# The last two of eight expert pairs joined on TensorE by one-hot matrices, and the source counts taken in the first aggregation

## The chip, the cores and the metric

The kernel runs on one core of a Trainium2 chip. The metric is the device time of one execution in microseconds (us). The core has TensorE (matmul), VectorE (DVE), ScalarE (ACT), GpSimd (POOL) and SyncE (SP), which issues most of the transfers. The engines run their own instruction streams in order, and wait for each other by semaphores.

## The reference

Two graph layers over 1024 nodes with 512 features. Each is an aggregation over the graph and an attention mixer side by side, then a mixture of experts. What matters here, cut to its core (`deg`, softmaxes and the second layer's experts left out):

```python
# layer 0, aggregation: adjacency without counts, symmetric norm
norm @ (xn @ W.T + b)
# layer 0, experts: each of 16 experts picks the 64 tokens with its highest scores
scores, tok_idx = top_k(probs.T, 64)
h = gelu(einsum('ecd,edh->ech', xf[tok_idx], w1) + b1[:, None, :])
y = (einsum('ech,ehd->ecd', h, w2) + b2[:, None, :]) * scores[..., None]
routed = zeros_like(xf).at[tok_idx.reshape(-1)].add(y.reshape(-1, 512))
x = x + routed + gelu(xf @ sw1 + sb1) @ sw2 + sb2
# layer 1, aggregation: mean over the edges of a source
sums = segment_sum((xn @ wn)[dst], src, 1024)
counts = segment_sum(ones_like(src), src, 1024)
x = x + xn @ wc + sums / counts[:, None] + bias + mixer(xn)
```

A token can be picked by several experts or by none, so the rows of the experts are added into the tokens' rows.

## The kernel before, in words

Tokens lie in 8 tiles of 128 partitions by 512 features (`X`, `XN`). Float32 products are split into a rounded high part and a rest (`H_hi`, `H_lo`, `XT_hi`, `XT_lo`), and matmuls run on the rounded type. `PS` is the PSUM, 8 banks of 128 x 512. The order of the work is written out by hand, a block of code for each engine, with semaphores between them; `step`, `settle` and `count` are helpers for these. Inside a stage nothing is moved by a planner.

*First aggregation* (layer 0). `CT` holds the number of edges from each source (columns) to each target (partitions and tiles) as 128 x 8 x 1024 float32. `AT` is the adjacency made of it. For each token tile m TensorE runs 16 matmuls into bank 4 + m % 4 (L1089, L1091), and VectorE scales the bank and adds it to `X` (L1740, semaphore `gnn_done`). From m = 4 on, TensorE waits until the addition of tile m - 4 has freed the bank. Ahead of these additions VectorE splits `H`, the tokens (L1708) and the weights of the mixer (L1717). The stage after it (`channel_rows`, L1000) waits for the last addition.

*Expert stage* (layer 0). 16 experts are taken in 8 pairs, two times 64 rows on 128 partitions. For each pair GpSimd gathers the rows (`G0`), TensorE transposes them and computes the hidden layer and the rows out (`hidden`, `hidden_T`, `rows_out`, the last into bank 4 + p % 2, semaphore `ey_ready`). VectorE scales the rows by the scores into `Y0`, one of two buffers (L1873, `ey_done`), and GpSimd scatters them with addition into two accumulators in DRAM, the first expert of a pair into the first and the second into the second (L542, `scattered0`, `scattered1`). A scatter waits for the one before on its accumulator. The accumulators are filled beforehand with `X` and with the rows of the shared expert. SyncE loads the expert weights two experts per pair on `ey_ready`, then three megabyte-size weights for the next layer (L414 to L416) and a small row (L417). After the last scatter it reads both accumulators back into `X` and `XN`, in 8 transfers of 512 KB (L423).

*While the scatters end*, TensorE sums `CT` over the targets for the number of edges of each source (L1192, 64 matmuls with one column out), and VectorE takes the greatest count over `CT` (L1875), which GpSimd reduces over the partitions. The counts divide the sums of the second aggregation; the greatest chooses between two forms of it.

*Norm before layer 1* (`norm(2, ...)`). For each tile VectorE adds the two accumulators (`add_routed`, L1593), takes the statistics (L1558, L1560) and writes the normed tile (L1575). TensorE transposes it (L935), ScalarE evicts it, and TensorE multiplies it with the weights `wn` (`wn_rows`, L1402, 4 float32 matmuls). ScalarE and VectorE split the result (`round_rows`, `split_rows`). The transposes used banks 0 to 3 and `wn_rows` 4 to 7.

## Time and profile before

| | us |
|---|---|
| median of 3 runs | 835.88 |
| lowest, highest | 832.21, 837.18 |
| the profiled execution | 837.82 |
| its span | 835.9 |

| engine | busy us | share |
|---|---|---|
| TensorE, matmuls | 729.3 | 87% |
| TensorE, weight loads | 469.5 | 56% |
| VectorE | 406.8 | 49% |
| ScalarE | 290.1 | 35% |
| GpSimd | 153.6 | 18% |

The mean granted clock of TensorE was 0.932 of full speed. Of the chain of work that ended last, 65% is TensorE's, 17% transfers, 9% VectorE's; the largest transfers in it are the scatters into `acc_scratch` with 5%. The time of an execution is a little longer than its span, which runs from the first to the last instruction. Views of the profile name an instruction by its line and by what it writes and reads. Behind an instruction stands how long its engine was idle before it, and what ended that.

### The profile page before, as it was taken

The page shows a single profiled execution, that of the slowest core. Times are in us where ns is not written, and L with a number is a line of the kernel's source. Part 1 is how long each engine was busy: PE and PEld are TensorE (multiplying, and loading weights), DVE is VectorE, ACT ScalarE, POOL GpSimd, SP SyncE. Part 2 cuts the span into 40 slices and gives each one's busy share as a digit, 9 for nine tenths or more (in the row PEclk, how much of TensorE's full clock was granted, in tenths as well). Part 3 has the DMA queues.
Part 4 walks back from the last instruction along what each step waited for, and adds up shares of the span by engine and source line. Part 5 has one row for each costly group of instructions (what it writes and reads, how often), then busy time and mean ns, then how long its engine had stood idle before and what let it go on. Part 6 is the DMA issues. An engine that isn't in the chain of part 4 may idle for free.

```text
span 835.9 us, 12448 instructions
## 1 busy us (share of the span) xinstructions
PE 729.3 (87%) x3753; PEld 469.5 (56%) x3756; DVE 406.8 (49%) x928; ACT 290.1 (35%) x725; POOL 153.6 (18%) x153
## 2 busy tenths in 40 slices
PE   4799996999989999979899899998289799798685
PEld 3344442776966444674587788787255465354332
DVE  6687885712776611265526882433862112122137
ACT  3778784404533232502304633312023232121110
POOL 1012122000022043410300000000126444242010
PEclk9899999999997999859999999999589999899898
DMA  8300000000006889771100010003989999989653
GB/s 282 111 0 0 1 0 0 1 1 1 1 1 220 335 281 373 233 220 51 51 2 1 0 51 1 1 1 137 400 327 396 407 407 399 400 316 410 248 183 127
DMA packets 51155, 133.34 MB, mean 160 GB/s; under 512 B 9466, under 2 KB 10378, under 8 KB 51104
## 3 DMA queue, kind: packets, MB, share of 16 engines
q1 hardware_dynamic: 43984, 120.06, 37.9%
q0 software_dynamic: 7120, 12.61, 5.1%
q8 instruction: 31, 0.51, 0.3%
q14 instruction: 20, 0.16, 0.1%
HBM read 120.31 MB, written 20.97 MB: 169 GB/s over the span
## 4 chain that ended last, share of the span: by engine, by line
PE 65%; DMA 17%; DVE 9%; issue 3%; SPq 2%; ACT 2%; POOL 1%; DVEq 1%; POOLq 0%; ACTq 0%
PE PS L968 15%; DMA acc_scratch<-H,ic_pair 5%; PE PS L1000 5%; PE PS L935 5%; PE PS L1058 4%; DMA W<-in_L_ffn_W_dram 4%; PE PS L1060 4%; PE PS L1330 4%; PE PS L1402 3%; PE PS L1070 3%; PE PS L1389 3%; DMA CT<-in_L_ffn_W_dram 2%; PE PS L1211 2%; DMA later<-in_L_ffn_W_dram 2%; PE PS L1089 2%
## 5 line engine op out<-in xcount | busy, mean ns | idle before, releaser
L1678 DVE TENSOR_SCALAR XN<-iota_h,edge_c 128x1024 f16 x156 | 67.4, 493 | 19.5 <-PE PS L1060 16.5
L566 POOL DMA_INDIRECT XN<-tok_scratch,rows_i x31 | 32.0, 1031 | 222.7 <-DVE rows_i L2031 207.5
L935 PE MATMUL PS<-ident,XN 128*128 128x128 f32 x274 | 50.8, 314 | 23.9 <-DVE XN L1575 16.3
L935 PEld LDWEIGHTS PS<-ident,XN 128*128 128x128 f32 x274 | 39.4, 192 | 55.3 <-issue 46.1
L1058 PE MATMUL PS<-XN,B 128*128 x156 | 60.7, 389 | 6.4 <-DVE XN L1678 3.3
L1060 PE MATMUL PS<-XN,B 128*128 x156 | 60.7, 389 | 0.0
L1892 DVE COPY B<-PS 128x512 f32<-128x512 f32 x31 | 21.4, 691 | 74.5 <-PE PS L1389 46.9
L632 ACT ACTIVATE sd<-mv,epsc 128x1 f32<-128x1 f32 x40 | 11.6, 293 | 109.6 <-DVE mv L1560 78.7
L574 POOL DMA_INDIRECT chosen_scratch<-B,rows_i x31 | 31.2, 1008 | 88.9 <-DVE B L1892 77.1
L515 POOL TENSOR_TENSOR X<-X,BC 128x512 f32<-128x512 f32 x16 | 20.4, 1294 | 134.7 <-DVE XN L1575 134.7
L872 ACT ACTIVATE XN<-PS,BC 128x32 f32<-128x32 f32 (+1 forms) x88 | 17.6, 306 | 67.9 <-PE PS L935 67.9
L968 PE MATMUL PS<-W_hi,XT_hi 128*128 128x512 f32 x96 | 39.1, 408 | 2.2 <-DVE later L1949 2.2
L682 ACT ACTIVATE B<-iota_h,B 128x128 bf16<-128x128 f16 x117 | 38.4, 391 | 1.3
L968 PE MATMUL PS<-W_lo,XT_hi 128*128 128x512 f32 x96 | 37.6, 392 | 0.0
L968 PE MATMUL PS<-W_hi,XT_lo 128*128 128x512 f32 x96 | 37.4, 390 | 0.0
L691 ACT ACTIVATE B<-B,onescol 128x256 bf16 x78 | 32.2, 449 | 15.0 <-PE PS L1060 15.0
L1885 DVE COPY XN<-PS 128x256 f32<-128x256 f32 x19 | 8.1, 425 | 56.1 <-PE PS L1330 56.1
L823 ACT ACTIVATE XN<-PS 128x512 f32<-128x512 f32 x31 | 18.8, 606 | 46.7 <-PE PS L935 46.7
L1058 PEld LDWEIGHTS PS<-XN,B 128*128 x156 | 15.5, 99 | 33.2 <-issue 19.0
L1000 PE MATMUL PS<-XT_hi,W_lo 128*128 128x512 f32 x96 | 32.4, 390 | 0.9 <-issue 0.9
L1402 PE MATMUL PS<-W,XT 128*128 128x512 f32 x64 | 29.9, 613 | 0.0
L636 ACT ACTIVATE XT<-PS 128x512 f32<-128x512 f32 x32 | 18.7, 591 | 30.9 <-PE PS L935 30.8
(401 smaller groups left out, 1619.8 us busy)
## 6 DMA issues: line engine op xcount, KB each, us to landing
later<-in_L_ffn_W_dram SPq DMA_DIRECT2D x48, 512.0 KB, 10.6
W<-in_L_ffn_W_dram SPq DMA_DIRECT2D x42, 512.0 KB, 13.5
CT<-in_L_ffn_W_dram SPq DMA_DIRECT2D x40, 512.0 KB, 15.5
later<-in_L_ffn_w_dram SPq DMA_DIRECT2D x20, 512.0 KB, 8.2
W<-in_L_ffn_w_dram SPq DMA_DIRECT2D x12, 512.0 KB, 9.9
CT<-chosen_scratch SPq DMA_DIRECT2D x8, 512.0 KB, 7.7
W<-in_L_mix_w_qkv_dram SPq DMA_DIRECT2D x3, 1024.0 KB, 11.5
X<-in_x_dram SPq DMA_DIRECT2D x4, 512.0 KB, 5.5
```

The costliest lines, as they stand in the source:

```text
L566: pool.indirect_dma_start(G1[u], None, toks[1], bass.IndirectOffsetOnAxis(ap=rows_i[:, 0, c:c + 1], axis=0), bounds_check=N - 1, oob_is_er ...
L574: pool.indirect_dma_start(chosen_d, bass.IndirectOffsetOnAxis(ap=rows_i[:, 1, c:c + 1], axis=0), Y1[u], None, bounds_check=2 * N - 1, oob_ ...
L682: ins = act.activation(away[:, j, :], iota_h[:, m * P:(m + 1) * P], ACT.Abs, bias=minus_dst[:, j:j + 1])
L691: act.activation(onehot_d[:, slots, :], away[:, pair, :], ACT.Relu, bias=onescol[:, 0:1], scale=-1.0).then_inc(S("onehot_d_ready"), 1)
L935: return pe.transpose(PS[0:w, bank, c0:c0 + rows], in_, ident[0:rows, 0:rows])
L968: ins = pe.matmul(PS[:, base + m % 4, 0:width], left[:, m, :], right, start=(n == 0), stop=(n == len(pairs) - 1))
L1000: ins = pe.matmul(PS[:, base + i % 4, :], w, x, start=(j == 0), stop=(j == len(parts) - 1))
L1058: pe.matmul(banks[0], targets, onehot_s[:, slot, 0:512].rearrange("p a n -> p (a n)"), start=False, stop=True, skip_group_check=True)
L1060: ins = pe.matmul(banks[1], targets, onehot_s[:, slot, 512:1024].rearrange("p a n -> p (a n)"), start=False, stop=True, skip_group_check=True)
L1330: ins = pe.matmul(PS[lanes, 2 + slot, 0:HID], GT1[slot][:, k, lanes], EW1[n % R1][:, k, :], start=(k == 0), stop=(k == K - 1))
L1402: ins = pe.matmul(PS[:, 4 + m % 4, :], XT[:, k, m * P:(m + 1) * P], W[:, 3, k, :], start=(k == 0), stop=(k == K - 1))
L1678: ins = dve.tensor_scalar(onehot_s[:, ds((v & 1) * 4 + j, 1), :], iota_h[:, :], edge_c[:, 0, ds(group * 4 + j, 1)], None, ALU.is_equal)
```

## The change

Three things.

1. The rows of pairs 6 and 7 (`SENT` = 6 pairs are still scattered) stay on the chip. ScalarE scales a pair's rows from PSUM into a rounded high part, VectorE makes the rest. Two one-hot matrices (`slot_of_token`, slot by token, 128 x 1024) are made by VectorE before the pairs. TensorE multiplies them with the four parts into all 8 banks, one bank per token tile (`join`), and VectorE adds the bank to the tile after the accumulators (`rows_added`).
2. The 64 matmuls of the source counts after the experts are gone. In the first aggregation VectorE sums `CT` over its 8 tiles, for half of the sources at a time (`sum_sources`), and TensorE sums that over the partitions with 4 small matmuls each, before tiles 5 and 7. The reciprocal moves there too. The maximum over `CT` moves ahead of the first addition there, and GpSimd's part of it ahead of its bias additions.
3. In the norm the transposes have banks 0 and 1, and `wn_rows` goes round banks 2 to 7, each when its bank has been added.

```diff
@@ norm and banks @@
+        slot_of_token = [hiddenf[:, i * N:(i + 1) * N] for i in range(PAIRS - SENT)]
+        joined = [(hiddenf[:, 2816:3328], hiddenf[:, 3328:3840]), (tokensf[:, 0:D], tokensf[:, D:2 * D])]
+        source_sum = zero_f[:, :]
...
-            return (4, 5, 6) if n % 2 else (0, 1, 2, 3)
+            return (4, 5, 6) if n % 2 else (0, 1) if n == 2 else (0, 1, 2, 3)
+        H_BANK = [2 + m % 6 for m in range(T)]
@@ SyncE @@
-                sp.wait_ge(*count(f"scattered{b}", 16 * PAIRS))
+                sp.wait_ge(*count(f"scattered{b}", 16 * SENT))
@@ GpSimd @@
-            for p in range(PAIRS):
+            for p in range(SENT):
                 pool.wait_ge(*count("ey_done0", p + 1))
@@ ScalarE, pairs @@
+                if p >= SENT:
+                    act.wait_ge(*count("ey_ready0", p + 1))
+                    act.activation(joined[p - SENT][0], PS[:, 4 + p % 2, :], ACT.Copy, scale=sc_pair[:, p:p + 1]
+                                   ).then_inc(S("rows_scaled"), 1)
@@ TensorE, first aggregation @@
                 if m >= 4:
                     pe.wait_ge(*count("gnn_done0", m - 3))
+                if m in (5, 7):
+                    half = (m - 5) // 2
+                    pe.wait_ge(*count("degree_step", 5 + half))
+                    for j in range(4):
+                        ins = pe.matmul(PS[:, 3, 4 * half + j:4 * half + j + 1], source_sum[:, j * P:(j + 1) * P], onescol[:, :],
+                                        start=True, stop=True, skip_group_check=True)
+                    ins.then_inc(S("deg_ready"), 1)
@@ TensorE, after the pairs @@
-            edges_by_source(slice(0, T))
+            def join(m, p):
+                for i, part in enumerate(joined[p - SENT]):
+                    ins = pe.matmul(PS[:, m, :], slot_of_token[p - SENT][:, m * P:(m + 1) * P], part,
+                                    start=(p == SENT and i == 0), stop=(p == PAIRS - 1 and i == 1))
+                return ins
+            pe.wait_ge(*count("ey_done0", PAIRS - 1))
+            for m in range(T):
+                if m != 5:
+                    join(m, SENT)
+            pe.wait_ge(*count("ey_done0", PAIRS))
+            for m in range(T):
+                if m == 5:
+                    join(m, SENT)
+                join(m, SENT + 1).then_inc(S("shared_ready"), 1)
@@ TensorE, wn_rows @@
-                if m == 3:
-                    pe.wait_ge(*count("deg_done", 2))
-                if m >= 4:
-                    pe.wait_ge(*count("h_done1", m - 3))
+                if m < 6:
+                    pe.wait_ge(*count("rows_added", H_BANK[m] + 1))
+                else:
+                    pe.wait_ge(*count("h_done1", m - 5))
@@ VectorE, add_routed @@
+                dve.wait_ge(*count("shared_ready", T + m + 1))
+                dve.tensor_tensor(X[:, m, :], X[:, m, :], PS[:, m, :], ALU.add).then_inc(S("rows_added"), 1)
+                dve.wait_ge(*count("rows_added", m + 1))
@@ VectorE, first aggregation @@
             split_weights(WIN)
-            for m in range(T):
+            step(dve.tensor_reduce(most[:, 0:1], CT[:, :, :].rearrange("p a b -> p (a b)"), AX_X, ALU.max))
+            settle()
+            dve.engine_nop().then_inc(S("most_ready"), 1)
+            def sum_sources(half):
+                if half:
+                    dve.wait_ge(*count("deg_ready", T + 1))
+                dve.tensor_reduce(source_sum, CT[:, :, half * D:(half + 1) * D].rearrange("p k n -> p n k"), AX_X, ALU.add
+                                  ).then_inc(S("degree_step"), 1)
+            sum_sources(0)
+            for m in range(T):
+                if m == T - 1:
+                    dve.wait_ge(*count("deg_ready", T + 2))
+                    step(dve.reciprocal(rcnt[:, :], PS[:, 3, 0:T]))
                 dve.wait_ge(*count("gnn_ready0", m + 1))
                 dve.wait_ge(*count("x_biased0", m + 1))
                 dve.scalar_tensor_tensor(X[:, m, :], PS[:, 4 + m % 4, :], dinv[:, m:m + 1], X[:, m, :],
                                          ALU.mult, ALU.add).then_inc(S("gnn_done0"), 1)
+                if m == 1:
+                    sum_sources(1)
@@ VectorE, pairs @@
+            for i, of_token in enumerate(slot_of_token):
+                step(dve.tensor_scalar(of_token, iota_h[:, :], chosen[:, SENT + i:SENT + i + 1], None, ALU.is_equal))
             keep_hidden(0)
...
+                if p >= SENT:
+                    dve.wait_ge(*count("rows_scaled", T + p - SENT + 1))
+                    high, low = joined[p - SENT]
+                    dve.scalar_tensor_tensor(low, PS[:, 4 + p % 2, :], sc_pair[:, p:p + 1], high.bitcast(F32), ALU.mult,
+                                             ALU.subtract).then_inc(S("ey_done0"), 1)
+                    continue
```

VectorE's stream from the last split of the mixer's weights to the next stage, first of the kernel before (`[waits ...]` are the semaphores that the row waits for):

```order
L1717 TENSOR_TENSOR W_lo<-W,W_lo 128x4x128 [waits w_rounded] x4
L1740 SCALAR_TENSOR_TENSOR X<-PS,dinv,X 128x512 [waits x_biased,gnn_ready] x8
L1791 MEMSET KV 128x512
```

and of the changed kernel:

```order
L1745 TENSOR_TENSOR W_lo<-W,W_lo 128x4x128 [waits w_rounded] x4
L1766 TENSOR_REDUCE most<-CT 128x1
L1768 ISA [waits dve_step]
L1773 TENSOR_REDUCE zero_f<-CT 128x512
L1783 SCALAR_TENSOR_TENSOR X<-PS,dinv,X 128x512 [waits x_biased,gnn_ready] x2
L1773 TENSOR_REDUCE zero_f<-CT 128x512 [waits deg_ready]
L1783 SCALAR_TENSOR_TENSOR X<-PS,dinv,X 128x512 [waits x_biased,gnn_ready] x5
L1780 RECIPROCAL rcnt<-PS 128x8 [waits deg_ready]
L1783 SCALAR_TENSOR_TENSOR X<-PS,dinv,X 128x512 [waits x_biased,gnn_ready]
L1836 MEMSET KV 128x512
```

The maximum and one of the two sums (its target `source_sum` lies in `zero_f`) now stand ahead of the first addition, and the second sum between the second and the third.

TensorE's stream from the last pair's rows to the first product of the norm, before:

```order
L1277 MATMUL PS<-later,H 64x512 x3
L1192 MATMUL PS<-onescol,CT 128x1 x64
L935 MATMUL PS<-ident,XN 128x128 [waits w3_in,xn_ready,ey_done,eh_done]
L935 MATMUL PS<-ident,XN 128x128 x3
L935 MATMUL PS<-ident,XN 128x128 [waits xn_ready]
L935 MATMUL PS<-ident,XN 128x128 x3
L1402 MATMUL PS<-W,XT 128x512 [waits xT_done]
```

and in the changed kernel:

```order
L1287 MATMUL PS<-later,H 64x512 x3
L1306 MATMUL PS<-H_hi 128x512 [waits ey_done]
L1306 MATMUL PS<-H_hi 128x512 x13
L1306 MATMUL PS<-XT_lo,H_hi 128x512 [waits ey_done]
L1306 MATMUL PS<-XT_lo,H_hi 128x512 x9
L1306 MATMUL PS<-H_hi 128x512 x2
L1306 MATMUL PS<-XT_lo,H_hi 128x512 x6
L946 MATMUL PS<-ident,XN 128x128 [waits w3_in,xn_ready,ey_done,eh_done]
L946 MATMUL PS<-ident,XN 128x128 [waits xn_ready]
L946 MATMUL PS<-ident,XN 128x128 x3
L1427 MATMUL PS<-W,XT 128x512 [waits rows_added,xT_done]
```

32 matmuls of 512 columns stand where 64 of one column stood, and the first product of the norm waits for an addition besides.

VectorE's stream at the first tile of the norm, before:

```order
L1593 TENSOR_TENSOR X<-X,XN 128x512 [waits x_in0]
L1558 BN_STATS st<-X 128x6 [waits dve_step]
L1560 BN_AGGR mv<-st 128x2 [waits dve_step]
L1593 TENSOR_TENSOR X<-X,XN 128x512
L1558 BN_STATS st<-X 128x6 [waits dve_step]
L1560 BN_AGGR mv<-st 128x2 [waits dve_step]
L1564 RECIPROCAL rs<-sd 128x1 [waits sd_ready]
```

and in the changed kernel:

```order
L1618 TENSOR_TENSOR X<-X,XN 128x512 [waits x_in0]
L1621 TENSOR_TENSOR X<-X,PS 128x512 [waits shared_ready,dve_step]
L1583 BN_STATS st<-X 128x6 [waits rows_added]
L1585 BN_AGGR mv<-st 128x2 [waits dve_step]
L1618 TENSOR_TENSOR X<-X,XN 128x512
L1621 TENSOR_TENSOR X<-X,PS 128x512 [waits shared_ready,dve_step]
L1583 BN_STATS st<-X 128x6 [waits rows_added]
L1585 BN_AGGR mv<-st 128x2 [waits dve_step]
L1589 RECIPROCAL rs<-sd 128x1 [waits sd_ready]
```

Each tile has one addition more, of a bank of PSUM.

## Rows read from the trace of the kernel before

**Rows 1.** Chain of waits, 286 to 412 us: start, length, what.
```profile
308.24 8.05 DMA acc_scratch<-H,ic_pair
...
343.19 8.27 DMA acc_scratch<-H,ic_pair
...
359.48 3.65 DMA acc_scratch<-H,ic_odd
...
363.63 5.09 DMA XN<-acc_scratch
...
374.83 1.12 PE PS L935 x4
375.94 4.64 PE PS L1402 x8
...
381.02 3.43 PE PS L1402 x8
```

**Rows 2.** Timeline of TensorE: start, length, engine, line, operation, count.
```profile
344.32 1.94 PE L1277 MATMUL PS<-later,H 128*64 128x512 f32 x8
```

**Rows 3.** Groups by line and shape, VectorE: busy us, mean ns, idle before.
```profile
L1875 DVE TENSOR_REDUCE most<-CT 128x1 f32<-128x8192 f32 x1 | 8.7, 8676 | 0.0
...
L1766 DVE TENSOR_REDUCE qs<-B 128x8 f32<-128x512 f32 x8 | 5.4, 678 | 0.0
```

**Rows 4.** Timeline of VectorE, expert stage and norm.
```profile
300.33 0.42 DVE L1863 COPY H<-PS 128x256 f32<-128x256 f32 x1 [3.17 <-PE PS L1256]
...
352.58 0.75 DVE L1873 TENSOR_SCALAR H<-PS,sc_pair 128x512 f32<-128x512 f32 x1 [7.72 <-DMA acc_scratch<-H,ic_odd]
...
368.74 0.69 DVE L1593 TENSOR_TENSOR X<-X,XN 128x512 f32<-128x512 f32 x1 [6.81 <-DMA XN<-acc_scratch]
369.46 0.69 DVE L1558 BATCH_NORM_STATS2 st<-X 128x6 f32<-128x512 f32 x1
...
386.05 0.69 DVE L1896 TENSOR_TENSOR H_lo<-PS,H_hi 128x512 fp32r<-128x512 f32 x1 [1.01 <-ACT H_hi L882]
```

**Rows 5.** Timeline of VectorE, end of the first aggregation.
```profile
158.08 2.06 DVE L1740 SCALAR_TENSOR_TENSOR X<-PS,dinv,X 128x512 f32<-128x512 f32 x3
162.95 0.75 DVE L1740 SCALAR_TENSOR_TENSOR X<-PS,dinv,X 128x512 f32<-128x512 f32 x1 [2.81 <-PE PS L1091]
...
177.45 0.75 DVE L1740 SCALAR_TENSOR_TENSOR X<-PS,dinv,X 128x512 f32<-128x512 f32 x1 [2.88 <-PE PS L1091]
```

**Rows 6.** One line each: shortest, median, longest ns; starts; shape.
```profile
L1971 DVE CAST tif<-ti x1: 176/176/176, 586.6 to 586.6; 128x16 f32<-128x16 uint32 x1
...
L2012 DVE CAST at<-at_i x2: 174/174/175, 595.3 to 607.8; 128x16 f32<-128x16 int32 x2
```

**Rows 7.** Busy time of the engines from 146.7 to 149.5, clock, DMA.
```profile
core 0: us, PE busy (x) PEld busy (x) DVE busy (x) ACT busy (x) POOL busy (x), PEclk, DMA share, GB/s
146.70:149.50 2.80, 2.78 (x7) 2.21 (x8) 2.80 (x5) 2.80 (x6) 0.00 (x0) 0.50 0.00 0
```

**Rows 8.** Chain of waits, 600 to 620 us.
```profile
602.88 6.47 DMA XN<-tok_scratch,rows_i
...
610.59 3.48 PE PS L1330 x16
...
615.63 1.88 PE PS L1330 x16
```

**Rows 9.** Instructions of L1192 alone, 347 to 350 us.
```profile
347.00:350.00 3.00, 3.00 (x29) 3.00 (x29) 1.00 0.95 306
```

**Rows 10.** Timeline of SyncE's queue, the weight loads.
```profile
342.90 0.38 SPq L414 DMA_DIRECT2D W<-in_L_gnn_wn_dram  x1
...
344.44 0.77 SPq L417 DMA_DIRECT2D BC<-in_L_ffn_b_dram  x1
```

**Rows 11.** DMA issues, 284 to 412 us: KB each, median us to landing.
```profile
BC<-in_L_ffn_b_dram SPq DMA_DIRECT2D x1, 64.0 KB, 11.1
```

**Rows 12.** Busy time of the engines from 350 to 355 us.
```profile
350.00:355.00 5.00, 5.00 (x30) 5.00 (x29) 2.42 (x2) 4.98 (x6) 2.50 (x2) 0.59 1.08 347
```

More of the change, by code:

```diff
@@ L34 @@
 PAIRS = E0 // 2
+SENT = PAIRS - 2
 E1 = 64
@@ L268, in build @@
         PTW = B1[0:2 * E0, 2048:2048 + N // 2]
+        hiddenf, tokensf = (f[:, :, :].rearrange("p a b -> p (a b)") for f in (H_hi, XT_lo))
+        slot_of_token = [hiddenf[:, i * N:(i + 1) * N] for i in range(PAIRS - SENT)]
+        joined = [(hiddenf[:, 2816:3328], hiddenf[:, 3328:3840]), (tokensf[:, 0:D], tokensf[:, D:2 * D])]
+        source_sum = zero_f[:, :]
         turned = B1[:, 2560:2560 + P]
@@ L1186, in _ @@
             token_rows("mix_ready0", 0, factor_pairs(0), "mix_done0", norm=1)
-            def edges_by_source(tiles):
-                for m in range(T)[tiles]:
-                    for k in range(T):
-                        ins = pe.matmul(PS[:, 7, m:m + 1], CT[:, k, m * P:(m + 1) * P], onescol[:, :],
-                                        start=(k == 0), stop=(k == T - 1), skip_group_check=True)
-                ins.then_inc(S("deg_ready"), 1)
             pe.wait_ge(*count("mix_done0", T))
```

20 lines of the change are left out of this document (7 added, 13 removed).

## The prediction

> **What bounds the kernel now.** TensorE is busy in 87% of the span, but the shares on the page say little about single stages. So I read the chain of waits first, between 286 and 412 us, then the timelines of the engines at the two places that the change touches. Pairs and tiles are counted from 0 where they have a number.
>
> In the expert stage the chain is not on an engine. It runs from scatter to scatter: each accumulator takes one at a time, so eight follow each other from 308.24 until the last one lands at 359.48 + 3.65 = 363.13. Then the sum is read back, 5.09 us to landing, and VectorE and TensorE start the norm [rows 1]. TensorE had the last pair's rows at 346.26 [rows 2], 17 us ahead of that landing. It fills the time with 64 one-column matmuls, the source counts. VectorE fills it with an 8.68 us maximum over the edge counts [rows 3]. Both are off the path there: the data arrive at 368.74 and find VectorE waiting for 6.81 us [rows 4].
>
> In the first aggregation (146.7 to 178) the bound is TensorE: a token tile takes (177.45 - 162.95) / 4 = 3.63 us, that is 16 matmuls of 0.227 us. VectorE has four stretches of 2.88 us idle there, which looks like room. But up to 158.08 it is packed with splits of tokens and weights, and only then comes to the first three additions, of which two are overdue [rows 5]. The fifth tile's matmuls reuse the bank of the first, and wait for VectorE's first addition.
>
> **Part 1, the first aggregation: a loss of 13.6 us.** The order of VectorE's work puts the maximum and the first sum of sources between the last split and the first addition.
>
> - The maximum is the same instruction as before, 8.68 us. The sum over half of the columns reads 4096 elements per partition. Two rows of reductions give the size: 8192 elements in 8676 ns and 512 in 678 ns [rows 3], so (8676 - 678) / 7680 = 1.041 ns for an element and 0.145 us beside it, or 4.41 us for 4096. What is new about it is the stride: the eight addends of a result lie 4 KB apart, and the two rows read side by side. Below this it can't go, since the rows show no reduction that takes more than an element in 1.04 ns. Above, I bound it by twice the time, 8.7 us. The nearest row with a stride is a copy of 16 elements 32 bytes apart: 176 ns, where one of 16 in a row takes 174 [rows 6]. Had each element taken twice as long, it would be 17 ns more. So I take 4.41 us, on thin evidence.
> - VectorE is then at the first addition at 158.08 + 8.68 + 4.41 = 171.1 (a few hundredths for waits and overlaps cancel), and done 0.75 later. TensorE's fifth tile, which started at 162.95, starts at 171.85: **8.9 us**.
> - In so long a gap the clock falls. After a time with little work, TensorE ran from 146.7 to 149.5 at a granted clock of 0.50, the lower level of 1.2 GHz, and lost half of 2.8 us = 1.4 [rows 7]. After the wait at 602.88 (6.47 us for data) the first 16 matmuls of L1330 took 3.48 instead of 1.88, 1.6 more [rows 8]. I take **1.5 us**; the ends are 0 and twice that as far as these two rows go, 3.0.
> - Four small matmuls stand ahead of the sixth tile. The 64 of before left 29 records in 3.0 us at full clock, two for a matmul [rows 9], so four take 8 x 0.103 = **0.8 us**.
> - VectorE starts its second sum only with these (it reuses the buffer): at 171.85 + 3.63 + 1.5 + 0.8 = 177.8. It is done at 182.2, and the third addition at 182.95. The seventh tile waits for that addition, while TensorE has finished the sixth at 177.8 + 3.63 = 181.4: **1.6 us** more.
> - Four more small matmuls stand ahead of the eighth tile: **0.8 us**. The reciprocal waits for them, well ahead of the last addition.
>
> The sum is 8.9 + 1.5 + 0.8 + 1.6 + 0.8 = 13.6. All of it is on the path, since TensorE's next stage (L1000) waits for the last addition. GpSimd's two steps on the maximum come before its bias additions, which are due only after the mixer. Everything up to the expert stage moves by the same amount.
>
> The Trainium skill ("SBUF — State Buffer", SBUF: two separate sides) says that the memory is read in lines of 16 bytes and that an access which goes to a new line each time pays for it. The sums' stride of 4 KB does that in every element, and the rule speaks against this change. With twice the time for both sums the loss would be about 22 us. The 32-byte row doesn't agree with it, as far as 16 elements can show.
>
> **Part 2, the expert stage and the norm after it: a gain of 8.1 us.**
>
> - Pairs 6 and 7 are no longer scattered. The last scatter is then that of pair 5, which started at 343.19 and whose second half landed at 352.56, since VectorE, which waited 7.72 us for it, goes on at 352.58 [rows 1, 4]. 363.13 - 352.56 = **10.6 us** less. The first six keep their times: their issue hung on each other and on the accumulator, and the weight loads that slowed the sixth (issued from 342.90, [rows 10]) are issued at the same point, when pair 6's rows are ready.
> - The readback now starts while these loads end: the last small one, issued at 344.44, landed 11.1 us later, at 355.5 [rows 10, 11]. The first megabyte back took 5.5 us from its issue (5.09 for its second half, issued 0.4 later), of which 3.0 is data at the 347 GB/s of 350 to 355 [rows 12]. 355.5 + 3.0 = 358.5, against 352.6 + 5.5 = 358.1: **0.4 us** back. The end above is 2 us, if the loads and the readback share badly.
> - Two one-hot matrices of 1024 columns are made ahead of the first hidden copy. VectorE was idle for 3.17 us there [rows 4]; at 1.04 ns for an element the two take 2.4. I put them at nothing.
> - The two halves of pair 7 are made by ScalarE and VectorE one after the other; at the 0.75 us of an old scaling [rows 4] each they are done by 347.8, and the join starts with pair 6 meanwhile. The join on TensorE is 32 matmuls: 7.3 us at 0.227, from 346.3 to 353.6, or to 360 at the lower clock. VectorE takes up one tile in 2.9 us from 358.5 on, so even the slow join is ahead of it. If the data came first after all, up to 1.5 us would be lost.
> - Each tile of the norm gets a second addition. From one addition to the next instruction are 0.72 us [rows 4]. Until the first matmul of L1402 starts, three tiles have gone through: 3 x 0.72 = 2.2, less 0.1 for the reciprocal that is gone from there: **2.1 us** back. After that TensorE is the bound with 3.44 + 0.44 = 3.88 a tile, and VectorE was idle for 1.01 us in each [rows 1, 4]. 0.72 fits, and 0.3 remains. That the transposes now have two banks and L1402's rows six costs nothing: the third tile's addition, for which the first group waits, is done before the transpose that stands ahead of it in the queue.
>
> 10.6 - 0.4 - 2.1 = 8.1. The clock after the gap was the low one before and I take it so again.
>
> **The sum.** The profiled execution took 837.82 us, with a span of 835.9. 837.82 + 13.6 - 8.1 = 843.3. It lay 1.94 above the median of 835.88, so **841.4 us** is the forecast against the median, 0.7% more. One per cent, 8.4 us, is about what a measurement of this kernel can tell from no change.
>
> **The rivals.**
>
> - *The strided sums take twice the time (slower by over 1%).* 2 x 4.3 = 8.5 more, 849.9 us. The first sum is on the path at full length, the second since TensorE waits at the seventh tile already. It decides from 5.8 us a sum on, which would be 844.3. For it: no row reads at such a stride. Against it: the 16 elements of [rows 6]. Chance 0.22. The rule from the page on SBUF named above would make this the case.
> - *TensorE keeps its clock.* The dense join runs up to 353.6, where before the one-column matmuls ran at 0.50. If TensorE came to the norm at full clock, the transpose before it and the first tile would be 0.7 and 1.2 us shorter (1.12 against 0.44, 4.64 against 3.44) [rows 1], and without a fall in the aggregation another 1.5: 838.0. Against it: some 8 us idle lie between, and a wait of 6.5 was followed by a low clock in [rows 8]. Chance 0.08.
> - *The end of the scatters doesn't move so far.* The readback is held by the tail of the weight loads, or the sixth scatter gets slower beside them: 2 to 3 us less gain, 844. Chance 0.10.
> - *The loss is hidden (faster by over 1%).* The last pairs' scatters would have to be worth 13.6 + 8.4 - 8.1 = 14 us more than I find, or VectorE would have to reach its first addition before the fifth tile. The dependence excludes the second, and the chain has only 10.6 between the landings. Chance 0.04, for what I don't see.
>
> **Numbers.** The forecast has 0.56. Of it and its neighbours a small part lies above 844.2. Faster by over 1%: 0.04. Slower: 0.22 for the first rival, 0.10 for parts of the third and for a clock that costs 3. Within 1%: 0.64. The range is 837.5 to 850.5: at the bottom the second rival, at the top the doubled sums; beyond them some 0.2 is left.
>
> **What will show it.** In the aggregation: the two reductions that write the row of sums at 4.4 us each (or 8.7), the gap before the fifth tile at 8.9, the granted clock after it, the gap before the seventh at 1.6, and the next stage (L1000's counterpart) starting 13.6 later. In the expert stage, counted from the first scatter (308.24): the last landing after 44.3 instead of 54.9 us, the first sum read back after 50.3, L1402's counterpart starting after 59.6 instead of 67.7, and then 3.88 a tile. I am wrong in the sign of the whole if VectorE does not hold up TensorE at the fifth tile, and in the size above all if the strided read is slow.

## The result: 1.9% slower, and the profile after

The changed kernel took 852.87 us (median of 4 executions, 849.8 to 854.7), against 836.53 us for the kernel before in executions beside it (832.21 to 839.52). The ratio is 1.0191, with a 95% interval from 1.0147 to 1.0235. It is 16.3 us slower. The forecast of 841.4 us was 11.5 us too low, and the time lies above the range, which ended at 850.5. The profiled execution of the changed kernel took 854.7 us, with a span of 852.9. The one of before took 837.82, with a span of 835.9, so the two spans differ by 17.0.

To find where they are, both traces are divided at the same seven events. Each figure is the time from the event before it, in us.

| stretch | before | after | difference |
|---|---|---|---|
| start of the program to the first aggregation | 146.72 | 146.75 | 0.0 |
| first aggregation to the first matmul of the next stage | 31.59 | 54.24 | +22.7 |
| from there over the mixer to the first scatter | 129.93 | 131.73 | +1.8 |
| first scatter to the issue of the first read back | 54.97 | 43.51 | -11.5 |
| that issue to the first addition of the norm | 5.53 | 6.99 | +1.5 |
| that addition to the first matmul of L1402 (now L1427) | 7.00 | 9.09 | +2.1 |
| from there to the second aggregation | 33.86 | 34.07 | +0.2 |
| the rest | 426.30 | 426.52 | +0.2 |

So the expert stage gained 11.5 - 1.5 - 2.1 - 0.2 = 7.7 us, where 8.1 were forecast. The first aggregation lost 22.7, where 13.6 were forecast. In the 1.8 between them the change adds only the two one-hot matrices, and kernel 1 below, which has no one-hot matrices, takes as long there as the changed kernel (131.65 and 131.73 us). What the 1.8 are is taken up in the last experiment.

**The first aggregation.** VectorE's timeline of the changed kernel, from the last split on (start, duration, engine, line, operation, output<-input, shapes, count, and in brackets the idle time before it and what ended that):

```profile
158.11 8.68 DVE L1766 TENSOR_REDUCE most<-CT 128x1 f32<-128x8192 f32 x1
166.83 7.03 DVE L1773 TENSOR_REDUCE zero_f<-CT 128x512 f32<-128x4096 f32 x1
173.78 1.40 DVE L1783 SCALAR_TENSOR_TENSOR X<-PS,dinv,X 128x512 f32<-128x512 f32 x2
182.06 7.27 DVE L1773 TENSOR_REDUCE zero_f<-CT 128x512 f32<-128x4096 f32 x1 [6.88 <-PE PS L1101]
189.25 2.71 DVE L1783 SCALAR_TENSOR_TENSOR X<-PS,dinv,X 128x512 f32<-128x512 f32 x4
```

The maximum starts where the last split ends, at the place of the first addition of [rows 5], and lasts 8.68. The two sums (L1773) last 7.03 and 7.27 us, not 4.41. They end where the first and the third addition start. TensorE's timeline in the same stretch shows both waits:

```profile
174.58 0.80 PE L1107 MATMUL PS<-H_hi,AT 128*128 128x512 f32 x1 [11.64 <-DVE X L1783]
175.17 0.63 PE L1109 MATMUL PS<-H_lo,AT 128*128 128x512 f32 x1
...
181.08 0.95 PE L1101 MATMUL PS<-onescol,zero_f 128*128 128x1 f32 x8
...
190.04 0.50 PE L1107 MATMUL PS<-H_hi,AT 128*128 128x512 f32 x1 [4.24 <-DVE X L1783]
...
190.93 0.63 PE L1109 MATMUL PS<-H_lo,AT 128*128 128x512 f32 x1
```

In the kernel before, the fifth tile started with this matmul:

```profile
162.75 0.39 PE L1089 MATMUL PS<-H_hi,AT 128*128 128x512 f32 x1
```

It now starts at 174.58, 11.8 us later. Tiles are measured here from start to start, since the row of a matmul reaches into the next one. Most of the fifth tile's matmuls follow each other at 0.43 us instead of 0.23, and the small matmuls behind it start at 181.08: 6.5 us against 3.63, 2.9 more. The small matmuls take 0.8. The seventh tile waits 4.24 us by its row, and starts 4.4 later than it could. Then the clock falls once more, inside that tile: it lasts from 190.04 to 195.41, 5.4 us, 1.7 more. The second small matmuls take 0.8, and 0.2 is left in the sixth and the eighth tile. 11.8 + 2.9 + 0.8 + 4.4 + 1.7 + 0.8 + 0.2 = 22.6, which is the stretch's loss up to rounding. Windows over the same tiles give the granted clock (columns: stretch, its length, busy time and instructions of PE, PEld, DVE, ACT and POOL, then PEclk, the share of the DMA engines and GB/s):

```profile
174.50:181.20 6.70, 6.62 (x18) 5.25 (x19) 0.68 (x2) 0.00 (x0) 0.00 (x0) 0.55 0.00 0
181.30:190.00 8.70, 4.50 (x23) 3.49 (x22) 7.94 (x3) 0.00 (x0) 0.00 (x0) 1.00 0.00 0
190.00:195.50 5.50, 5.46 (x18) 4.35 (x18) 1.96 (x3) 0.00 (x0) 0.00 (x0) 0.69 0.00 0
```

The mean of the fifth tile lies near the lower level (0.5, that is 1.2 GHz), that of the seventh between the two levels, and in the sixth tile between them it is 1.00 again. In the kernel before the same stage ran at 1.00 from 160 to 178.

**The expert stage.** The chain of waits of the changed kernel (start, duration, what), which answers to [rows 1]:

```profile
369.10 7.05 DMA acc_scratch<-H,ic_odd
...
376.23 0.37 SPq L430
...
376.64 6.56 DMA XN<-acc_scratch
...
383.22 0.70 DVE X L1618
...
383.95 0.70 DVE X L1621
...
391.40 1.11 PE PS L946 x4
392.52 5.00 PE PS L1427 x8
397.51 0.44 PE PS L946 x4
397.95 3.44 PE PS L1427 x8
```

The scatters start at 332.72, and the last one lands at 369.10 + 7.05 = 376.15, 43.4 us later. It is the sixth pair's. The landing from the memory takes 6.56 us from its issue, where [rows 1] had 5.09. L1618 is the addition of the two accumulators and L1621 the added one with the joined rows. It costs 0.72 a tile, and from the second full tile on TensorE keeps to 0.44 + 3.44 = 3.88. The join itself is on no chain. TensorE's timeline has it far ahead of the data:

```profile
369.94 3.49 PE L1306 MATMUL PS<-H_hi 128*128 128x512 f32 x14
...
375.99 1.52 PE L1306 MATMUL PS<-XT_lo,H_hi 128*128 128x512 f32 x6
388.60 1.09 PE L946 MATMUL PS<-ident,XN 128*128 128x128 f32 x4 [11.09 <-DVE XN L1600]
...
392.31 5.20 PE L1427 MATMUL PS<-W,XT 128*128 128x512 f32 x8
```

It ends at 377.5, 5.7 us before the first sum comes back (383.2). TensorE then waits 11.09 us, and its first transposes (1.1 instead of 0.44) and its first eight matmuls (5.0 in the chain, instead of 3.44) run slow, as in [rows 1].

### The profile page after: what moved, and what is told of

Read it like the earlier page. It is cut to its first block, busy times and chain, and to the rows that moved or that the text cites. A ratio compares the mean times of both kernels' runs of the same rounds, so it can differ in the third digit from the quotient of the medians.

```text
span 852.9 us, 12312 instructions
## 1 busy us (share of the span) xinstructions
PE 724.3 (85%) x3676; PEld 460.9 (54%) x3676; DVE 427.4 (50%) x940; ACT 291.5 (34%) x727; POOL 148.3 (17%) x149
## 4 chain that ended last, share of the span: by engine, by line
PE 63%; DMA 16%; DVE 12%; issue 5%; SPq 2%; ACT 2%; POOL 1%; DVEq 0%; ACTq 0%; POOLq 0%
PE PS L979 15%; PE PS L1011 5%; PE PS L946 5%; PE PS L1069 4%; PE PS L1071 4%; DMA W<-in_L_ffn_W_dram 4%; DMA acc_scratch<-H,ic_pair 4%; PE PS L1355 3%; PE PS L1427 3%; PE PS L1081 3%; PE PS L1414 3%; PE PS L1221 2%; DMA later<-in_L_ffn_W_dram 2%; PE PS L966 2%; DMA CT<-in_L_ffn_W_dram 2%
## 5 line engine op out<-in xcount | busy, mean ns | idle before, releaser
L639 ACT ACTIVATE sd<-mv,epsc 128x1 f32<-128x1 f32 x40 | 11.6, 293 | 101.2 <-DVE mv L1585 72.8
L1107 PE MATMUL PS<-H_hi,AT 128*128 128x512 f32 x64 | 29.0, 454 | 18.3 <-DVE X L1783 15.9
L883 ACT ACTIVATE XN<-PS,BC 128x32 f32<-128x32 f32 (+1 forms) x88 | 17.6, 306 | 67.5 <-PE PS L946 67.5
L834 ACT ACTIVATE XN<-PS 128x512 f32<-128x512 f32 x31 | 18.8, 606 | 46.9 <-PE PS L946 46.9
L1427 PE MATMUL PS<-W,XT 128*128 128x512 f32 x64 | 30.2, 620 | 0.0
## 6 DMA issues: line engine op xcount, KB each, us to landing
later<-in_L_ffn_W_dram SPq DMA_DIRECT2D x48, 512.0 KB, 10.6
W<-in_L_ffn_W_dram SPq DMA_DIRECT2D x42, 512.0 KB, 13.6
```

The costliest lines, as they stand in the source:

```text
L1107: pe.matmul(PS[:, 4 + m % 4, :], AT[:, k, m * P:(m + 1) * P], H_hi[:, k, :], start=(k == 0), stop=False)
L1427: ins = pe.matmul(PS[:, H_BANK[m], :], XT[:, k, m * P:(m + 1) * P], W[:, 3, k, :], start=(k == 0), stop=(k == K - 1))
```

## The experiments

The theory: the join is worth what was forecast, and the miss lies in the first aggregation. There the sums are slow because each of their addends lies 4 KB from the one before, and every wait of TensorE costs it its clock on top. The rivals: the sums are slow for another reason (what they add up to, or something beside them), the loss comes from the two parts meeting, or the clock falls for its own reasons.

Five kernels ran in one series with the kernel before (836.53 us in 25 executions), and the last three in another series (before: 839.92 in 23 executions, 831.15 to 845.01). Ratios are against the kernel before of the same series. The changed kernel was not run again in either; its 852.87 us were measured beside four executions of the kernel before, with the same median of 836.53. Each kernel has one profile, the kernel before two (kernel 8 is the second).

### 1. The early sums without the join

The kernel before, with the changed kernel's first aggregation: maximum, two sums and small matmuls there, the 64 one-column matmuls and the late maximum gone, but all eight pairs scattered.

```diff
 kernel before
+            sum_sources(0)
             for m in range(T):
+                if m == T - 1: ... reciprocal
...
+                if m == 1:
+                    sum_sources(1)
...
-            edges_by_source(slice(0, T))
-            step(dve.tensor_reduce(most[:, 0:1], CT...))
```

> The kernel before with the second part of the change only: maximum, both sums and the source-count matmuls in the first aggregation, all eight pairs still scattered. Theory (the loss lies wholly in the first aggregation, by VectorE holding up TensorE): the stage after it starts 22.7 us later than before, and everything after that is the same, so about 836.5 + 22.7 = 859. Rival (part of the loss is made by the join, through the banks or the norm): less than 20 us here, below 856. Second rival (taking the maximum and the 64 matmuls out of the end of the expert stage is itself a gain): under 857, with the readback or the norm earlier.

Measured: 860.28 us (858.9 to 863.51), ratio 1.0247 (1.0183 to 1.031). In its profile the aggregation takes 54.22 us, as in the changed kernel (54.24). From the first scatter to the read back are 54.70, to the first addition 5.11, and to the first wide matmul 6.92, all as before. The two parts do not meet: one loses some 22.6, the other gives back 7 to 8 in these two kernels, which is also the distance between their medians (860.28 - 852.87 = 7.4). That gain varies from profile to profile. From the first scatter to the norm's first wide matmul, the changed kernel takes 59.6 us, and the other kernels with the same join take 58.7 (kernel 4), 61.2 (6), 61.7 (3) and 63.3 (2). Without the join it is 67.5 in the kernel before and 66.7 to 67.0 in kernels 1, 5 and 8. So one pair of profiles shows a gain of anything from 3.4 to 8.8. Most of it is the scatters: six pairs land in 43.3 to 46.9 us with the same code. Why is open.

### 2. The same sums where VectorE is idle

The changed kernel, with both sums and the maximum moved behind the last addition of the aggregation, beside the matmuls of the next stage; the small matmuls stand ahead of the fourth and the eighth group of that stage.

```diff
 changed kernel
-            sum_sources(0)
             for m in range(T):
...
-                if m == 1:
-                    sum_sources(1)
...
             step(dve.memset(KV[:, :], 0.0))
             settle()
+            sum_sources(0)
+            sum_sources(1)
+            ... reciprocal, maximum
             for g in range(2):
                 dve.wait_ge(*count("k_done0", 2 * g + 2))
```

> The changed kernel, but both sums, their small matmuls and the maximum come after the last addition of the first aggregation, where VectorE waited 25.5 us in the kernel before; TensorE takes the small matmuls ahead of the fourth and the eighth group of the stage after. Theory: the three gaps in the aggregation vanish, TensorE has 1.6 us more in the next stage, and the 7.7 us of the expert stage stay: 836.5 + 1.6 - 7.7 = about 830 to 831, faster than before. Rival (the sums and the maximum, 7 + 7.3 + 8.7 us, overrun the idle time): up to 3 us more, 834. Rival (the gain of the expert stage came from what stood ahead of it): no faster than 836.

Measured: 835.35 us (829.58 to 840.97), ratio 0.9974 (0.9931 to 1.0016). The loss of the aggregation is gone (31.98 us against 31.59 before). But the work is longer than the idle time there. VectorE's timeline of this kernel:

```profile
179.24 7.52 DVE L1773 TENSOR_REDUCE zero_f<-CT 128x512 f32<-128x4096 f32 x1
188.03 7.52 DVE L1773 TENSOR_REDUCE zero_f<-CT 128x512 f32<-128x4096 f32 x1 [1.28 <-PE PS L1112]
...
199.94 8.63 DVE L1836 TENSOR_REDUCE most<-CT 128x1 f32<-128x8192 f32 x1
208.61 2.47 DVE L1783 TENSOR_REDUCE kmax<-XN 128x1 f32<-128x1024 f32 x2
```

and of the kernel before:

```profile
203.79 1.22 DVE L1744 TENSOR_REDUCE kmax<-XN 128x1 f32<-128x1024 f32 x1 [25.05 <-ACT XN L770]
```

The mixer's first maximum (kmax) starts 29.84 us after the next stage began, where it was 25.48 before: 4.4 us late. The mixer's softmax makes up 1.7 of it (30.77 until the norm's first addition, against 32.43). That was the rival's case, an overrun, of 2.7 us in the end. It is not all of the distance to the 830 or 831 that I expected: in this kernel's profile the scatters and the read back took 3.7 us longer than in the changed kernel's, and the stretch ahead of the scatters 1.6 longer than in the kernel before, which are the variations met under kernel 1 and in the last experiment. The loss is gone; the interval doesn't show this kernel to be faster than the kernel before.

### 3. The same number of addends, side by side

The changed kernel, with the view of the sums changed: the eight addends of each result lie next to each other. The source counts of this kernel are therefore not those of the reference.

```diff
 changed kernel
-dve.tensor_reduce(source_sum, CT[:, :, half * D:(half + 1) * D].rearrange("p k n -> p n k"), AX_X, ALU.add
+dve.tensor_reduce(source_sum, CT[:, 4 * half:4 * half + 4, :].rearrange("p a (n k) -> p (a n) k", k=T), AX_X, ALU.add
```

> The changed kernel with each sum reading eight addends that lie side by side instead of 4 KB apart, the same 4096 elements (it adds the wrong edges; the counts are left wrong). Theory (the stride is what takes 7.0 and 7.3 us in place of 4.4): each sum takes 4.4 us, and with it the first gap shrinks by 2.6 and the one before the seventh tile by 2.8; with some of the clock's loss, 847 or less. Rival (512 results cost the time, each one at the end of a short group): the sums stay near 7 us and the time near 853.

Measured: 843.43 us (839.84 to 851.25), ratio 1.0073 (1.0038 to 1.0108), 9.4 us less than the changed kernel. VectorE's timeline, and then the tiles of TensorE that waited:

```profile
167.64 4.42 DVE L1773 TENSOR_REDUCE zero_f<-CT 128x512 f32<-128x4096 f32 x1
...
179.66 4.42 DVE L1773 TENSOR_REDUCE zero_f<-CT 128x512 f32<-128x4096 f32 x1 [6.29 <-PE PS L1101]
```

```profile
172.77 0.79 PE L1107 MATMUL PS<-H_hi,AT 128*128 128x512 f32 x1 [7.65 <-DVE X L1783]
178.68 0.95 PE L1101 MATMUL PS<-onescol,zero_f 128*128 128x1 f32 x8
184.80 0.50 PE L1107 MATMUL PS<-H_hi,AT 128*128 128x512 f32 x1 [1.39 <-DVE X L1783]
```

The sums take 4.42 us, the forecast's 4.41, and everything then follows the forecast's own steps. The fifth tile starts 172.77 - 147.55 = 25.2 us after the first, where it was 162.75 - 146.72 = 16.0 before: it is 9.2 late (forecast 8.9). TensorE's own wait there is only 7.65, because in this execution its first tile ran long at the lower clock (6.5 us, against 5.1 in the kernel before), and the wait hides that. The wait before the seventh is 1.4 by its row (forecast 1.6), and the second batch of small matmuls follows that tile 3.8 us after its start (188.58): after so short a wait the clock did not fall. The stage takes 46.61 us, 15.0 more than before, against the 13.6 of the forecast. Most of the difference is the fifth tile at the lower clock (from 172.77 to 178.68, 2.3 us over 3.63, where I took 1.5), and the rest small remainders. The step between this kernel and the changed one is 54.24 - 46.61 = 7.6 us in that stage: 5.5 for the two sums themselves, and 2.2 for the two tiles behind the waits (0.6 and 1.6). I compare the stage and not the whole spans: the profiled execution of this kernel took 851.25 us, the longest of its ten, and its scatters alone took 3.5 us longer than the changed kernel's.

### 4. TensorE kept busy in its waits

The changed kernel, with 48 matmuls whose results nobody reads ahead of the fifth tile's wait, and 17 ahead of the seventh's.

```diff
 changed kernel
             for m in range(T):
+                for _ in range({4: 48, 6: 17}.get(m, 0)):
+                    pe.matmul(PS[:, 0, :], AT[:, 0, 0:P], H_hi[:, 0, :], start=True, stop=True, skip_group_check=True)
                 if m >= 4:
                     pe.wait_ge(*count("gnn_done0", m - 3))
```

> The changed kernel with 48 and 17 matmuls, whose results nobody reads, into a free bank of PSUM ahead of the waits for the fifth and the seventh tile, so that TensorE works through the gaps. Theory (the fall of the granted clock after the gaps costs 3.0 and 1.9 us): the fifth and sixth tile take 3.63 us each, about 848. Rival (what is slow there is something else than the clock, or the filling holds up the tiles): no change from 853.

Measured: 849.4 us (843.36 to 852.96), ratio 1.0114 (1.0073 to 1.0156), 3.5 us less than the changed kernel. The aggregation takes 50.64 us instead of 54.24. First windows and then VectorE's timeline of this kernel:

```profile
160.00:175.00 15.00, 15.00 (x67) 12.40 (x67) 14.96 (x2) 0.00 (x0) 0.56 (x2) 1.00 0.00 1
175.00:190.00 15.00, 13.69 (x63) 10.85 (x62) 10.84 (x7) 0.00 (x0) 0.00 (x0) 1.00 0.00 1
```

```profile
167.82 7.50 DVE L1775 TENSOR_REDUCE zero_f<-CT 128x512 f32<-128x4096 f32 x1
...
180.81 7.51 DVE L1775 TENSOR_REDUCE zero_f<-CT 128x512 f32<-128x4096 f32 x1 [4.16 <-PE PS L1103]
```

The granted clock stays at 1.00. So the two slow tiles (2.9 + 1.7 = 4.6 us from start to start; the 3.0 and 1.9 of the expectation reach to the end of the last row) come from the waits. Of these 4.6 the kernel gets 3.6 back. The sums take 0.47 and 0.24 longer here, beside the busy TensorE. And a tile behind a wait takes 3.78 us at the full clock too, 0.15 more than in an unbroken row of tiles, as the seventh of kernel 3 did. 4.6 - 0.7 - 2 x 0.15 = 3.6. The intervals of this kernel's and the changed kernel's ratios just touch, so it is the profile that shows this step.

### 5. The strided read by itself

The kernel before, with nine reductions of 4096 elements to 512 results at its very end, all from the same tile. They differ in how far apart the eight addends of a result lie: 4 KB as in the changed kernel, side by side, 8, 16, 32 and 128 bytes, 2 KB, 4080 bytes, and 4 KB again with a maximum for the sum.

```diff
 kernel before
+            step(dve.tensor_reduce(outs, views[0], AX_X, ALU.add))
+            settle()
+            step(dve.tensor_reduce(outs, views[1], AX_X, ALU.add))
+            settle()
...
```

> The kernel before with nine more reductions at its very end, all of 4096 addends in groups of eight over the edge counts, that differ only in how far the eight lie apart: 4 KB (as in the change), side by side, 8 bytes, 16 bytes, 32 bytes, 128 bytes, 2 KB, 4080 bytes, and 4 KB again with a maximum for the sum. Only their own durations are read. Theory (a new short line of memory for each addend costs the time): 4.4 us side by side and at 8 bytes, and near 7 us from 16 or 32 bytes on, whatever the distance. Rival (the 4 KB distance is special, a conflict between parts of the memory): 4.4 us for all up to 128 bytes, 7 us for 4 KB and 2 KB, and less at 4080 bytes. The third possibility, that short groups cost it, is excluded if side by side takes 4.4.

Measured, in the order given:

```profile
830.65 7.03 DVE L2178 TENSOR_REDUCE H<-CT 128x512 f32<-128x4096 f32 x1
837.71 4.42 DVE L2180 TENSOR_REDUCE H<-CT 128x512 f32<-128x4096 f32 x1
842.17 4.42 DVE L2182 TENSOR_REDUCE H<-CT 128x512 f32<-128x4096 f32 x1
846.62 7.40 DVE L2184 TENSOR_REDUCE H<-CT 128x512 f32<-128x4096 f32 x1
854.05 7.47 DVE L2186 TENSOR_REDUCE H<-CT 128x512 f32<-128x4096 f32 x1
861.56 7.03 DVE L2188 TENSOR_REDUCE H<-CT 128x512 f32<-128x4096 f32 x1
868.62 7.03 DVE L2190 TENSOR_REDUCE H<-CT 128x512 f32<-128x4096 f32 x1
875.69 7.03 DVE L2192 TENSOR_REDUCE H<-CT 128x512 f32<-128x4096 f32 x1
882.76 7.03 DVE L2194 TENSOR_REDUCE H<-CT 128x512 f32<-128x4096 f32 x1
```

Here no other engine is at work, and the first row has the same 7.03 us as in the changed kernel. It is the stride that costs: up to 8 bytes it is free, and from 128 on an addend takes (7.03 - 0.145) / 4096 = 1.68 ns instead of 1.04. From 16 on the distance hardly matters (16 and 32 bytes take 0.4 us more than the rest), and neither a distance that is no power of two (L2192) nor another operation (L2194) changes it. The Trainium skill ("SBUF — State Buffer", SBUF: two separate sides) describes this: lines of 16 bytes, of which an engine has to hit each at least twice to read at full speed. With a step of 8 bytes two addends share a line, with 16 none do. The trace agrees with that rule at every step measured. The price, which the prediction's rival put at twice the time, is 1.6 times (1.7 at 16 and 32 bytes).

### 6. Whole-tile additions instead of strided sums

Kernel 2, with the sums made as seven additions of whole rows of 1024, all side by side, and the eight small matmuls in one batch.

```diff
 kernel 2
-            sum_sources(0)
-            sum_sources(1)
-            dve.wait_ge(*count("deg_ready", T + 2))
+            for k in range(1, T):
+                ins = dve.tensor_tensor(source_sum, source_sum if k > 1 else CT[:, 0, :], CT[:, k, :], ALU.add)
...
+            dve.wait_ge(*count("deg_ready", T + 1))
```

> The kernel with the sums late, but each of the two strided reductions is replaced by plain additions of whole tiles (seven of 1024 elements, 1.22 us each, 8.6 us together in place of 15.0), one batch of eight small matmuls, and then the maximum. Theory (late sums and maximum overran VectorE's idle time by 4.4 us, and the time is otherwise the gain of the expert stage): the key maximum waits 25.5 to 26 us as before instead of 29.8, TensorE pays 1.6, and the time is about 832. Rival (the overrun was harmless, what held the time at 835 is elsewhere): no better than the 835 of the late sums.

Measured: 831.37 us (825.02 to 834.83), ratio 0.9913 (0.9877 to 0.9949): faster than the kernel before. VectorE's timeline:

```profile
179.05 1.23 DVE L1827 TENSOR_TENSOR H<-CT 128x1024 f32<-128x1024 f32 x1
180.31 7.53 DVE L1827 TENSOR_TENSOR H<-H,CT 128x1024 f32<-128x1024 f32 x6
...
191.58 8.63 DVE L1834 TENSOR_REDUCE most<-CT 128x1 f32<-128x8192 f32 x1
205.85 1.22 DVE L1777 TENSOR_REDUCE kmax<-XN 128x1 f32<-128x1024 f32 x1 [5.64 <-ACT XN L777]
```

The seven additions take 8.8 us for what the two strided sums did in 15.0 (in kernel 2), although they read 7 x 2 x 1024 elements instead of 8192. VectorE is then idle for 5.64 us before the mixer's first maximum. That maximum still starts 27.27 us into the stage, 1.8 later than before. It waits for ScalarE, and ScalarE for TensorE, which has no idle time ahead of these groups but takes the small matmuls among them:

```profile
189.58 1.84 PE L1112 MATMUL PS<-onescol,H 128*128 128x1 f32 x16
```

They hold up the next group by 1.7 us (191.28). The expectation had this cost of 1.6 and yet put the maximum at 25.5 to 26 us; with the small matmuls ahead of it, 27 is what it can reach. In the profile this kernel comes to the norm's first addition 59.77 us into the stage, kernel 2 after 60.61 and the kernel before after 57.91. So the whole rows are worth 0.8 us there, against kernel 2. The rest of the step from 835.35 to 831.37 is not shown to be theirs: the two kernels' intervals overlap.

### 7. Half of the join held back

Kernel 6, with the eighth pair's matmuls of the join issued only when the first tiles have come back from memory, so that TensorE does not come to the norm out of a long wait.

```diff
 kernel 6
             pe.wait_ge(*count("ey_done0", PAIRS))
+            join(5, SENT)
+            pe.wait_ge(*count("x_in0", 48))
             for m in range(T):
-                if m == 5:
-                    join(m, SENT)
                 join(m, SENT + 1).then_inc(S("shared_ready"), 1)
```

> The same with the join of the last pair held back until the first tiles have been read back, so that TensorE works directly ahead of the norm. Theory (the norm's first tile runs at the low clock because TensorE was idle for some 10 us ahead of it): its first group of eight records takes near 3.4 us instead of 5.0, its transposes 0.44 instead of 1.1, and 1.5 to 2 us are gained on the kernel with the adds late: 830. Rival (the bank of the first tile comes too late, or the clock does not rise in time): no gain, or up to 1 us lost.

Measured: 828.8 us (824.86 to 838.15), ratio 0.9895 (0.9856 to 0.9934). TensorE's timeline:

```profile
344.51 3.94 PE L1310 MATMUL PS<-H_hi 128*128 128x512 f32 x16
356.62 6.58 PE L1310 MATMUL PS<-XT_lo,H_hi 128*128 128x512 f32 x16 [8.16 <-DMA XN<-acc_scratch]
363.03 0.60 PE L946 MATMUL PS<-ident,XN 128*128 128x128 f32 x4
...
365.90 3.60 PE L1431 MATMUL PS<-W,XT 128*128 128x512 f32 x8
```

The held half takes the low clock upon itself (6.58 us for 16 matmuls, against 3.94 for the 16 before), and the norm's first eight wide matmuls take 3.60 instead of 5.61 in kernel 6. VectorE waits for the first of the held matmuls for 0.66 us. From the first addition to the second aggregation are 41.9 us (9.30 + 32.56), against 43.6 in kernel 6 (9.10 + 34.47): 1.7 gained in the profile, where the other kernels with the join lie between 43.0 and 44.0. The medians differ by 2.6, and their intervals overlap, so the times don't show that this step gains; the profile shows the mechanism. Both kernels are shown to be faster than the kernel before, by about 1%.

### 8. The kernel before once more

Nothing is changed; one execution with a profile, for what varies by itself.

> The kernel before, unchanged, for a second profile. The profiled executions of all changed kernels took 1.5 to 4 us longer than the one of before between the first addition of the mixer and the first scatter (73.6 to 76.3 us against 72.0), a stretch that the change does not touch, with a fall of the granted clock in the norm in it. Theory (that fall comes and goes from one execution to the next): this one may show 72 or 74. Rival (the change brings it): again 72.0, here and in every profile of before.

Measured: 834.4 us, span 832.5. From the norm's first addition after the mixer to the first scatter it takes 70.36 us, less than the 72 to 74 that the theory had in mind. The first profile of the kernel before has 72.02, and kernel 5, the same code up to its end, 70.38. The changed kernel has 73.79, kernels 1 to 3 have 73.6 to 73.7, kernel 4 has 76.3, and kernels 6 and 7 have 68.8. Kernels 2, 3, 4, 6 and 7 have the changed kernel's code in this stretch, so the same code varies there by more than the 1.8 us of the table, and differs in its granted clock: from 268 to 276 us, in the mixer's norm, it was 0.58 in the changed kernel's profile. But none of the three profiles of the unchanged kernel came up to 73.8. So the 1.8 are not charged to the change, and it is not shown either that they would have come without it; why the clock falls there in one execution and less in another stays open.

## Why the prediction was wrong, step by step

- **The size of the strided sum: this step failed.** "So I take 4.41 us, on thin evidence." It took 7.03 and 7.27. The row that I took for it, a copy of 16 elements 32 bytes apart [rows 6], was 2 ns longer than its neighbour, and at the price that kernel 5 shows for 32 bytes it would have been 16 x 0.75 = 12 ns longer. I didn't ask whether a copy so short can show it at all. The bound from above, 8.7, held. Kernel 3 shows the stride as the cause, in place, and kernel 5 by itself. The rival "the strided sums take twice the time" had the mechanism right, a chance of 0.22, and a point from which it decides, 5.8 us a sum, that both sums passed. The rule of the Trainium skill on lines of 16 bytes, which the prediction names, was right about the direction, and I weighed a row of 16 elements over it.
- **The gaps: their mechanism was right, and their sizes came from that step.** 11.8 instead of 8.9 and 4.4 instead of 1.6: the sums' 2.6 and 2.9, and 0.2 for a misreading, as the fifth tile had started at 162.75 and not at the 162.95 of VectorE's addition. With the sums at 4.42 both gaps came out nearly as forecast, 9.2 and 1.4 (kernel 3).
- **The clock after the gap: this term was mis-sized.** 1.5 was taken, with 3.0 as the upper end. It measured 2.9 in the changed kernel, 2.8 in kernel 1, and 2.3 in kernel 3, after a shorter wait. Of my two rows one follows a time with little work and the other a wait of 6.5 us [rows 7, 8]; neither is a wait of 11.6. The first of them also varies by itself: that first tile of the aggregation took 1.5 us more than 3.63 in the changed kernel and 2.9 more in kernel 3, with the same code ahead of it. And the second gap was given no clock term at all. Forecast at 1.6 us it needed none (in kernel 3, 1.4 us left the clock alone); at 4.4 it cost 1.7. Kernel 4 shows both as consequences of the waits.
- **The small matmuls: right.** 0.81 each, where 0.8 were taken.
- **All of the loss is on the path: right.** The next stage starts 22.7 later, and all behind it moves with it.
- **The end of the scatters: right.** The last landing came after 43.4 us (forecast 44.3); the gain was 11.5 instead of 10.6. It is one execution: in the other kernels with the join the last landing came after 41.9 to 46.9 us. Kernels 2 and 3, with 45.8 and 46.9, come near the third rival, which had 2 to 3 us less gain at this place.
- **The tail at the read back: right in kind, too small.** 0.4 taken, 1.5 measured, inside the bound of 2. In the other kernels with the join it varies from 5.65 us (kernel 3) to 8.29 (kernel 2), against 4.97 to 5.64 in kernels without it. What of it is the weight loads I didn't isolate.
- **The second addition in each tile of the norm: right.** 2.1 us by the third tile, and 3.88 a tile after that. The one-hot matrices (1.40 us) and the join cost nothing, and TensorE's clock was low at the start of the norm as it was before (0.50 from 388 to 393 us), so the second rival, that it keeps its clock, did not come about.

So Part 2 was 7.7 for 8.1, and Part 1 was 22.7 for 13.6. Of the 9.1 us missed there, 5.5 are the sums' own length, 3.1 the two clock terms, 0.2 the misread start and 0.3 small remainders. Together with 0.4 of Part 2 and the 1.8 of the stretch between, that is 11.3 of the 11.4 by which the forecast missed the profiled execution (843.3 for 854.7). That Part 2 came so near is partly luck: the scatters gave 0.9 more than forecast and the read back took 1.1 more, and the two cancel, so that the norm's first wide matmul came 59.6 us after the first scatter, as forecast to a tenth, where the other kernels with the same join took 58.7 to 63.3.

The range also failed, by 2.4 us. The rival's own price, 849.9, came from the doubled sum alone and kept the clock at 1.5, although the same rival makes both waits longer, and behind the longer waits the clock cost more (2.9 and 1.7 us, against 2.3 and 0.15 in kernel 3). Costs that grow together have to be added up together when the end of a range is set.

## What to carry to other kernels

Work is hidden beside an engine only if the consumer behind it isn't due: here VectorE's idle time came after two overdue additions, and the same work behind the last addition took away the loss of 22.7 us (kernel 2). Done in whole rows it was 6 us shorter, of which 0.8 showed in the time of the stage (kernel 6). Before a reduction over a strided view is priced by rows of contiguous reads, look at the step in bytes: on this chip's VectorE it cost 1.6 to 1.7 times from 16 bytes on, and additions of whole rows did the same sum in 8.8 instead of 15.0 us. A wait of TensorE should be priced with the clock that it costs afterwards, by rows of waits of the same length, and again for each wait that it makes longer.

## What the runs showed of the hardware

- VectorE's reductions read 4-byte elements that are 128 bytes or more apart at 1.68 ns each instead of 1.04 (kernel 5: 7.03 us for 4096). At 16 and 32 bytes it was 7.40 and 7.47 us. Why the nearer steps are a little dearer is not settled.
- The same strided sum took 7.03 us while TensorE stood, and 7.50 to 7.52 while it ran (kernels 2 and 4), and 7.27 in the changed kernel, where it ran for half of the time. The sum side by side took 4.42 in either case (kernel 3). That TensorE's own reads are the cause was not tested.
- After a wait of 11.64 us TensorE's next 16 matmuls took 2.9 us more than the 3.63 of an unbroken row (2.8 in kernel 1), after one of 7.65 they took 2.3 more (kernel 3), after one of 4.24 they took 1.7 more, in the changed kernel and in kernel 1 alike, and after one of 1.39 they took 0.15 more, which they also took at the full clock. After the wait of 4.24 the first matmul still took 0.50 us; 0.9 us later they took 0.63, and the tile ended at 0.39 again.
- What such a fall costs also varies between executions: the aggregation's first tile, with the same code and the same wait of 2.45 us ahead of it, took 5.1 us in the kernel before, the changed one and kernel 1, 5.5 to 5.7 in kernels 2, 4, 6, 7 and 8, and 6.5 in kernel 3.
